# Masked queries beside plain keys for the second scores of a gated cross attention, two heads in one moving side

### What is the reference?

```python
# x (128, 64, 128), ctx_1024 (128, 64, 128), 16 heads of 8, float32
q = _to_heads(_layernorm(x) @ Wq + bq)
k = _to_heads(ctx_1024 @ Wk + bk)
v = _to_heads(ctx_1024 @ Wv + bv)
scores = jnp.einsum('bhqd,bhkd->bhqk', q, k) / jnp.sqrt(8.)
attn = jax.nn.softmax(scores, axis=-1)
x = x + jnp.tanh(g_xattn[0]) * (merge_heads(jnp.einsum('bhqk,bhkd->bhqd', attn, v)) @ Wo + bo)
gates = softmax of the two largest of x[:, 0, :] @ Wr.T over 8 experts
x = x + jnp.tanh(g_ffn[0]) * (h + sum over experts of gate * Bw_e (A_e h)), h = _layernorm(x)
```

### What does the change do?

In the second scores the stationary side becomes the plain keys of a batch and the moving side the masked queries, which now hold the two heads of a pair index side by side (128 columns). The output of one matmul goes to two stretches of 64 columns, 256 columns apart. ScalarE writes the masked queries `qm` from `qT`, four instructions a part, and `kT` gets a second buffer, as it is now read by PE too. The masked keys stay as they are for the first scores.

```diff
--- before.py
+++ after.py
@@ -124,8 +124,9 @@
 
 
         xnT = sb("xnT", [D, PART_TOK])
-        kT = sb("kT", [P, PART_TOK])
+        kT = each(sb, "kT", 2, [P, PART_TOK])
         qT = each(sb, "qT", 2, [P, PART_TOK])
+        qm = sb("qm", [P, PART_B, 2, GROUP_PAIRS, SEQ])
         km = each(sb, "km", 2, [P, PART_B, GROUP_HEADS, SEQ])
         vb = each(sb, "vb", 2, [P, PART_B * GROUPS, GROUP_PAIRS, GROUP_ROWS])
         s_top = each(sb, "s_top", 2, [P, PART_TILES, GROUPS, GROUP_ROWS])
@@ -193,7 +194,7 @@
 
         ln1_steps, rstd1_ready, xn_ready = sem("ln1_steps"), sem("rstd1_ready"), sem("xn_ready")
         xnT_filled, xnT_taken = sem("xnT_filled"), sem("xnT_taken")
-        q_filled, q_taken = sem("q_filled"), sem("q_taken")
+        q_filled, q_taken, q_masked = sem("q_filled"), sem("q_taken"), sem("q_masked")
         k_filled, k_taken, k_masked = sem("k_filled"), sem("k_taken"), sem("k_masked")
         v_filled, v_taken = sem("v_filled"), sem("v_taken")
         s_filled, s_max = sem("s_filled"), sem("s_max")
@@ -346,9 +347,10 @@
                 act.wait_ge(k_filled, p + 1)
                 if p == 0:
                     act.wait_ge(bias_taken, 1)
-                else:
-                    act.wait_ge(k_masked, GROUP_HEADS * p)
-                nc.scalar.activation(kT[:], ps_y[:, 0:PART_TOK], ACT.Identity, bias=qk_bias[:, 1:2]).then_inc(k_taken, 1)
+                if p >= 2:
+                    act.wait_ge(k_masked, GROUP_HEADS * (p - 1))
+                    act.wait_ge(st_filled, p - 1)
+                nc.scalar.activation(kT[p % 2][:], ps_y[:, 0:PART_TOK], ACT.Identity, bias=qk_bias[:, 1:2]).then_inc(k_taken, 1)
 
             def take_xnT(p):
                 act.wait_ge(xnT_filled, p + 1)
@@ -372,6 +374,18 @@
                 act.wait_ge(a_steps, 2)
                 for e4 in range(E4):
                     nc.scalar.activation(a_c[:, e4, :], a_in[:, e4, :], ACT.Identity, bias=a_mean[:, e4:e4 + 1]).then_inc(a_ready, 1)
+
+            def mask_queries(p):
+
+                act.wait_ge(q_taken, p + 1)
+                act.wait_ge(masks_ready, 1)
+                if p >= 1:
+                    act.wait_ge(st_filled, p)
+                for j2 in range(2):
+                    for a in range(GROUP_PAIRS):
+                        j = 2 * a + j2
+                        nc.scalar.activation(qm[:, :, j2, a, :], qT[p % 2][:].rearrange("p (b q) -> p b q", b=PART_B), ACT.Copy,
+                                             scale=head_mask[:, j:j + 1]).then_inc(q_masked, 1)
 
             def take_values(p):
                 act.wait_ge(v_filled, p + 1)
@@ -432,6 +446,7 @@
             take_xnT(0)
             place_experts()
             take_keys(1)
+            mask_queries(0)
             tanh_gates()
             take_xnT(1)
             take_topT(0)
@@ -440,6 +455,7 @@
             take_values(0)
             take_expert_products(0)
             for p in range(1, PARTS):
+                mask_queries(p)
                 if p < LAST:
                     take_xnT(p + 1)
                     take_keys(p + 1)
@@ -509,7 +525,7 @@
                 if p >= 2:
                     dve.wait_ge(st_filled, p - 1)
                 for j in range(GROUP_HEADS):
-                    nc.vector.tensor_scalar(km[p % 2][:, :, j, :], kT[:].rearrange("p (b k) -> p b k", b=PART_B), head_mask[:, j:j + 1], None, ALU.mult).then_inc(k_masked, 1)
+                    nc.vector.tensor_scalar(km[p % 2][:, :, j, :], kT[p % 2][:].rearrange("p (b k) -> p b k", b=PART_B), head_mask[:, j:j + 1], None, ALU.mult).then_inc(k_masked, 1)
 
             def take_queries(p):
                 dve.wait_ge(q_filled, p + 1)
@@ -750,14 +766,13 @@
 
             def key_scores(p):
 
-                for a in range(GROUP_PAIRS):
-                    for b in range(PART_B):
-                        for j2 in range(2):
-                            for g in range(GROUPS):
-                                rows_of = slice(GROUP_ROWS * g, GROUP_ROWS * g + GROUP_ROWS)
-                                col = 512 * g + PART_TOK * a + SEQ * b
-                                mm(ps_s[SEQ * j2:SEQ * j2 + SEQ, col:col + SEQ], km[p % 2][rows_of, b, 2 * a + j2, :],
-                                   qT[p % 2][rows_of, SEQ * b:SEQ * b + SEQ], start=a == 0 and b == 0, stop=False)
+                pe.wait_ge(q_masked, GROUP_HEADS * (p + 1))
+                for b in range(PART_B):
+                    for j2 in range(2):
+                        for g in range(GROUPS):
+                            rows_of = slice(GROUP_ROWS * g, GROUP_ROWS * g + GROUP_ROWS)
+                            mm(s_bank(g)[SEQ * j2:SEQ * j2 + SEQ, :].rearrange("p (a q) -> p a q", a=GROUP_PAIRS)[:, :, SEQ * b:SEQ * b + SEQ],
+                               kT[p % 2][rows_of, SEQ * b:SEQ * b + SEQ], qm[rows_of, b, j2, :, :], start=b == 0, stop=False)
 
             def less_maxima(p):
                 pe.wait_ge(topT_taken, p + 1)
```

### What does the profiler show before the change?

One profiled execution on the slowest core, in us unless ns is written; L12 is line 12 of the kernel. 1 busy time (PEld: TensorE's weight loads), 2 busy tenths in 40 slices (PEclk: granted clock), 3 DMA queues, 4 the chain that ended last, 5 costly groups with the idle time before them and its releaser, 6 DMA issues.

```text
span 69.3 us, 3160 instructions; the slowest of 8 cores (67.5 to 69.3 us)
## 1 busy us (share of the span) xinstructions
PE 56.5 (82%) x1391; PEld 40.2 (58%) x1391; DVE 42.2 (61%) x127; ACT 26.3 (38%) x62; POOL 21.9 (32%) x47
## 2 busy tenths in 40 slices
PE   3999999992999969999985999939947789959510
PEld 1363448661668657768753758727735778839400
DVE  1489249970478997849990749991615974130450
ACT  3542254570791502950601960230970053513000
POOL 5877960000059998076000050000050004170000
PEclk9999999999999999999999999999999999999997
DMA  0958970000000000000000000000000000012022
GB/s 2 213 111 143 297 273 24 0 9 0 0 9 0 9 0 14 0 9 0 9 0 0 5 9 0 9 0 9 0 9 0 0 0 0 9 63 88 0 72 79
DMA packets 2319, 2.56 MB, mean 37 GB/s; under 512 B 257, under 2 KB 2050, under 8 KB 2306
## 3 DMA queue, kind: packets, MB, share of 16 engines
q1 hardware_dynamic: 2162, 2.23, 11.4%
q10 hardware_dynamic: 144, 0.13, 1.1%
HBM read 1.84 MB, written 0.52 MB: 34 GB/s over the span
## 4 chain that ended last, share of the span: by engine, by line
PE 72%; issue 11%; DVE 6%; ACT 6%; DVEq 0%; ACTq 0%
PE ps_s L759 9%; PE ps_s L770 7%; PE ps_s L739 7%; PE ps_o L796 5%; PE ps_x L668 5%; PE ps_o L790 4%; PE ps_s L867 4%; PE ps_y L703 4%; ACT wT L398 3%; PE ps_s L668 3%; PE ps_z L691 3%; PE ps_y L835 3%; PE ps_z L748 2%; PE ps_x L682 2%; PE ps_x L714 2%
## 5 line engine op out<-in xcount | busy, mean ns | idle before, releaser
L398 ACT ACTIVATE wT<-ps_s 128x1024 f32<-128x1024 f32 x8 | 7.8, 1021 | 11.6 <-PE ps_s L770 11.6
L528 DVE TENSOR_REDUCE s_top<-ps_s 128x8 f32<-128x512 f32 x16 | 9.9, 682 | 3.4 <-PE ps_s L739 3.4
L288 POOL TENSOR_TENSOR rstd<-var_eps,minus_half 128x2 f32<-128x2 f32 x4 | 2.8, 700 | 25.2 <-DVE var_eps L487 25.2
L759 PE MATMUL ps_s<-qT,km 32*64 32x64 f32 x512 | 6.8, 231 | 1.7 <-issue 1.7
L770 PE MATMUL ps_s<-topT,spread 32*64 32x256 f32 x128 | 5.6, 389 | 2.5 <-issue 2.5
L759 PEld LDWEIGHTS ps_s<-qT,km 32*64 32x64 f32 x512 | 6.0, 130 | 2.6 <-issue 2.6
L273 POOL TENSOR_TENSOR rstd<-var_eps,minus_half 128x2 f32<-128x2 f32 x4 | 3.0, 747 | 10.6 <-DVE var_eps L487 10.6
L520 DVE TENSOR_SCALAR qT<-ps_z,qk_bias 128x256 f32<-128x256 f32 x4 | 1.9, 483 | 6.9 <-PE ps_z L691 6.9
L796 PEld LDWEIGHTS ps_o<-wT,vb 128*32 128x32 f32 x256 | 4.9, 110 | 1.4
L278 POOL TENSOR_SCALAR xn<-xt,mean_var,rstd 128x128 f32<-128x128 f32 x6 | 5.2, 873 | 0.4 <-POOL rstd L273 0.2
L796 PE MATMUL ps_o<-wT,vb 128*32 128x64 f32 x256 | 5.2, 219 | 0.0
(11 more groups left out here) (137 smaller groups left out, 107.0 us busy)
## 6 DMA issues: line engine op xcount, KB each, us to landing
xt<-x_dram SPq DMA_DIRECT2D x4, 128.0 KB, 4.3
cT<-ctxT_dram SPq DMA_DIRECT2D x4, 128.0 KB, 5.4
out_dram<-res SPq DMA_DIRECT2D x4, 128.0 KB, 1.8
a_in<-a_dram SPq DMA_DIRECT2D x1, 256.0 KB, 5.1
bwT<-bwT_dram SPq DMA_DIRECT2D x1, 256.0 KB, 5.5
w_rest<-w_rest_dram SPq DMA_DIRECT2D x1, 132.5 KB, 5.2
w_qk<-w_qk_dram ACTq DMA_DIRECT2D x1, 129.0 KB, 3.1
rows<-rows_dram SPq DMA_DIRECT2D x1, 0.5 KB
```

The lines of the kernel that those rows point to most:

```text
L398: nc.scalar.activation(wT[p % 2][:, :, a, :], ps_s[:].rearrange("p (g a q) -> p g a q", a=GROUP_PAIRS, q=PART_TOK)[:, :, a, :], ACT.Exp, s ...
L528: nc.vector.tensor_reduce(s_top[p % 2][:, :, g, 0:GROUP_HEADS], s_bank(g).rearrange("p (t j k) -> p t j k", t=PART_TILES, k=SEQ), AX_X, AL ...
L759: mm(ps_s[SEQ * j2:SEQ * j2 + SEQ, col:col + SEQ], km[p % 2][rows_of, b, 2 * a + j2, :], qT[p % 2][rows_of, SEQ * b:SEQ * b + SEQ], start= ...
```

### What were the times without the change?

| | us |
|---|---|
| median of 3 runs (lowest to highest) | 71.86 (71.61 to 71.96) |
| the profiled execution's own time | 71.06 |
| its span on core 1, the slowest of 8 (67.5 to 69.3) | 69.3 |
| PE busy, x1391 matmuls | 56.5 (82% of the span) |
| DVE busy | 42.2 (61%) |
| ACT busy | 26.3 (38%) |
| POOL busy | 21.9 (32%) |
| chain that ended last: PE, issue, DVE, ACT | 72%, 11%, 6%, 6% |

### What was expected?

PE was taken to bound the kernel where the change acts; 1.7 us (passes) + 3.0 (issue) - 0.2 (masks) - 0.3 (VectorE) = 4.2 us, from 71.86 to 67.7 us, range 65.9 to 70.2 us.

### Faster or slower?

Run time went down by 8.6%.

The changed kernel takes 65.88 us (median of 4 runs, 65.11 to 66.33) against 71.79 us before (median of 4 too): a ratio of 0.914, with a 95% interval of 0.905 to 0.923, or 5.9 us less. In some executions some of the cores run a few per cent longer, often at a lower granted clock; the ratios and intervals here leave such executions out, while the medians hold them. The forecast was 67.7 us, with 65.9 as the lower end of its range.

A forecast was written before the change was run, and what follows sets the result against it.

The forecast's parts named there:

- issue: PE inside the second scores or the maxima behind them: instruction supply runs dry, 3 of 4.2 us of idle time go.
- The passes: Second scores on PE: 64 passes of 128 columns take 1.1 us, 0.4 us less a part, 1.7 us in all.
- ScalarE's masks: ScalarE, 16 masks: at most 1.9 us a part, fitting its idle time; delays in part 0 lose about 0.2 us.
- VectorE: Part 1: VectorE idles only 0.61 us for part 2's queries, so an earlier PE loses some 0.3 us waiting.
- The reserve of 1.2 us: PE's stops around the second scores: only 3.0 of 4.2 us were forecast to go.

### Why was the prediction right in its direction and too small?

**The main cause.** Most of the 5.9 us come from stops of PE that are gone. The kernel before stopped in or behind the second scores because PE used its instructions up faster than they came. Its stream holds 2 x 1391 instructions (a weight load and a matmul for each pass) and came in 11 packets of 16 KB, one block of about 126 passes each, no two begun less than 3.4 us apart on core 1. There PE went on 2.4 to 2.8 us after such a packet began, and its four stops lie 252, 380 and 252 passes apart, whole numbers of blocks; 128 second-score passes need only about 1.5 us. The stops took 2.8 to 4.3 us a core, and after the change, with 64 passes, they are zero on all eight. Cutting the new matmuls in two again, in the old order and with masks, buffers and operands kept, brought 4.0 us of stops back on core 1 at the same passes and the time to 72.96 us (1.014 of the kernel before). About 2.9 us of work that nothing reads, put in the middle of the scores, cost 0.2 us (-0.1 to 0.5) in the kernel before and 2.9 us (2.2 to 3.7) in the changed one.

The Trainium skill, page "Runtime: NRT & Kernel Launch", section "Instruction fetch mechanics", says that the instruction memory is refilled in blocks of 16 KiB, 256 instructions, and that crossing a boundary is mostly hidden. The trace agrees on the block (16 KB and 253 instructions of PE a packet) and not on the hiding: 4.2 us of 69.3 stood open on core 1.

**The step that was mis-sized: issue.** The prediction named the supply of instructions as the larger term, priced it by the 4.2 us of idle time that the waits listed, and let 3.0 of them go. All of them went, and they were worth more than 4.2 us. I take the stage from the first second-score matmul of a part to the first matmul behind the maxima, in which the stops lay. In the four parts together it fell on core 1 from 15.3 to 8.0 us, by 7.3 us, leaving out a new wait for VectorE at the end of part 3. Without a stop the stage took 2.47 us with 128 passes (seen in part 0 of the kernel before when 64 narrow passes ahead had moved its instructions by half a block) and takes 2.00 us with 64. So the passes account for 4 x 0.47 = 1.9 us, and 5.4 us belong to the stops. That is 2.4 us above the 3.0 of the forecast; larger losses on other engines, and shorter stops on most other cores, brought the error of the whole sum down to 1.7 us (4.2 forecast, 5.9 measured).

The extra 1.2 us is a matter of how idle time is counted, and no slowness of the passes. The profile's idle time begins where the last pass ends, 0.22 us after its start for a pass of the scores and 0.39 us for one of the maxima, while in an unbroken run the next pass starts within 0.01 to 0.04 us. Two stops of each kind make 1.2 us, and 4.2 + 1.2 = 5.4.

**The passes.** Half as many passes, twice as wide, were forecast to save 0.4 us a part, by the rate of the wide first scores. Measured are 0.47 us where no stop disturbs the stage. This term was right.

**ScalarE's masks.** Forecast at most 1.9 us a part, hidden in idle time in parts 1 to 3, and a loss of 0.2 us in part 0 by delaying ScalarE's key copy and expert means. They take 1.7 us, and in parts 1 to 3 ScalarE still waits for PE after them, 0.48 us at least. In part 0 PE waited 0.34 us for the masks themselves and 0.39 us for the exponentials behind them: from the first second scores of part 0 to the first scores of part 1 core 1 gained 6.45 - 4.73 = 1.72 us of the 2.19 us that the stage gave. So 0.5 us was lost, more than the 0.2 forecast and by another path.

**VectorE.** Forecast was a loss of 0.3 us in part 1, where an earlier PE has to wait for it. PE now waits 0.47 us there for the residual before it can transpose it, and from the first scores of part 1 to those of part 2 core 1 gained 9.60 - 8.69 = 0.91 us of the 1.27 us of the stage: 0.36 us lost, about as forecast. The prediction had no term for part 3, where PE now waits 0.51 us for VectorE's `oT`; 0.3 us of that came back, as the wait for ScalarE's `vb` behind it fell from 0.93 to 0.63 us.

**The whole.** From the second scores of part 0 to the product with the values of part 3 core 1 went from 37.89 to 31.31 us: 6.6 us less, of the 7.3 us that the stage gave. The slowest core gains less than core 1, which had nearly the longest stops: the time fell by 5.9 us, the median span by 5.6 us. The reserve of 1.2 us for stops that would stay or move to other instructions was not needed: with half a block of instructions put ahead, the changed kernel still showed none on five cores and at most 0.5 us on the others. Where the block boundaries fall does matter in the kernel before, where the same shift left 2.1 to 3.0 us of stops in an execution of 70.10 us; three others took 71.79 to 72.70 us.

### What carries over to other kernels?

Where PE shows "issue" before a pass that waits for nothing, hold it against the packets of the instruction queue: if it goes on a steady time after a packet begins (2.4 to 2.8 us here) and the stops lie whole blocks apart (about 126 passes here), count passes and not columns. Take the price of a stop from start to start, not from the idle time in the row. Two narrow matmuls that share a stationary side or can be made to share it are worth joining far beyond their columns (0.47 us a part here against 1.4 us for the stop that went with them). A test for it costs one run: work put in ahead of the stop is nearly free if the supply is the limit (0.2 us for 2.9 us here).

### What did the runs show that I had not expected?

A stop of the supply costs more than the idle time of its row: 5.4 us of stage for 4.2 us on core 1, since that time is counted from the end of the last pass and not from its start.

On core 2 of the changed kernel the load of `bwT` landed late, ScalarE's masks of part 0 came late with it, and PE waited 1.59 us for them. When PE began again, its clock fell to the lower level (0.50, which is 1.2 GHz) for some 3 us; the granted clock is the number before the last two:

```profile
13.00:14.00 1.00, 0.01 (x2) 0.01 (x2) 0.00 (x0) 1.00 (x5) 0.00 (x0) 1.00 0.00 0
14.00:15.00 1.00, 1.00 (x41) 1.00 (x49) 0.98 (x4) 0.54 (x2) 0.00 (x0) 0.57 0.00 0
15.00:16.00 1.00, 1.00 (x46) 0.96 (x40) 0.97 (x5) 0.53 (x2) 0.00 (x0) 0.50 0.06 16
16.00:17.00 1.00, 1.00 (x30) 0.65 (x16) 0.48 (x2) 0.75 (x3) 0.00 (x0) 0.50 0.00 0
```

Its stage of part 0 took 3.6 us (13.99 to 17.57) in place of 2.0. On core 1, where PE waited 0.34 us at the same place, the clock stayed at 1.00. So the masks of part 0 can cost the slowest core more than their own length. A kernel with them placed earlier was not tried.
